# Gate logits of the last batch from the raw residual, undivided exponents, and a second bank for a value product

### Which function is being tuned?

```python
# third: cross attention, 16 heads
x = x + tanh(g_xattn[1]) * cross_attention(layernorm(x), ctx)
# fourth: mixture of 64 experts, 8 for each token
x2 = layernorm(x)                       # (x - mean) / sqrt(var + 1e-5)
logits = x2 @ gate_w.T
probs = softmax(logits)
top_w, top_i = top_k(probs, 8)
pos = place of each choice within its expert, in order of tokens
xg[expert, pos] = x2                    # at most 128 rows for an expert
y = (silu(xg @ w_gate) * (xg @ w_up)) @ w_down
x = x + tanh(g_ffn[1]) * sum over the 8 choices of top_w * y
```

### Which lines change?

For the last batch, the transposes take the residual tile itself, and the norm's scale enters in the exponent (and in the maximum). The gate's columns are centred once, early, for all batches, so that the mean drops out. For all batches the eight are chosen on exponents before division, and the weights are divided afterwards. The value product of the last unit but one goes to the queries' bank, and the last three output products stand behind the next value product in TensorE's order.

```diff
@@ -262,7 +262,7 @@
         bank = lambda k, n=1: ps[:, 512 * k:512 * (k + n)]
 
 
-        S_PS, Q_PS, PT_PS, PV_PS = bank(0), bank(1)[:, 0:L], bank(2), bank(3)[:, 0:L]
+        S_PS, Q_PS, PT_PS = bank(0), bank(1)[:, 0:L], bank(2)
         AO, Y, M7, RT = bank(4), bank(5), bank(7), bank(6)
 
         ld_ctx, ld_ctx2, ld_in, ld_small, ld_x, ld_kv = (sem("ld_ctx"), sem("ld_ctx2"), sem("ld_in"), sem("ld_small"),
@@ -383,6 +383,9 @@
             if b < NB - 1:
                 return b, ((i, 0), (i, 1))
             return b, ((2 * (i % 8), i // 8), (2 * (i % 8) + 1, i // 8))
+
+
+        pv_place = lambda t: bank(1 if t == NU - 2 else 3)[:, 0:L]
 
         def ao_place(b, a):
 
@@ -848,7 +851,7 @@
             def pv_evac(t):
                 act.wait_ge(pv_ps, t + 1)
                 wait(act, ao_ps, t - 1)
-                act.activation(attT[t % 2], PV_PS, ACT.Copy).then_inc(att_sb, 1)
+                act.activation(attT[t % 2], pv_place(t), ACT.Copy).then_inc(att_sb, 1)
 
             def rT_evac(b, h):
                 k = 2 * b + h
@@ -859,7 +862,7 @@
             def rexp(b, h):
                 act.wait_ge(rmax_done, 2 * b + h + 1)
                 act.activation(rp[:, h], RT[:, DM:DM + NE], ACT.Exp, bias=rsm[:, h, 0:1],
-                               accum_out=rsm[:, h, 1:2]).then_inc(rexp_done, 1)
+                               scale=1.0 if b < NB - 1 else rmv[:, h, 2:3], accum_out=rsm[:, h, 1:2]).then_inc(rexp_done, 1)
 
             for s in range(4):
                 decay(s)
@@ -1202,9 +1205,12 @@
             def pv(t):
                 b = t // NH
                 pe.wait_ge(pT_sb, t + 1)
-                wait(pe, att_sb, t)
+                if t == NU - 2:
+                    pe.wait_ge(q_sb, NU)
+                else:
+                    wait(pe, att_sb, t if t < NU - 2 else t - 1)
                 for c in range(2):
-                    ins = mm(PV_PS, ctxn[:, 2 * b + c], pT[t % 2][:, c], c == 0, c == 1)
+                    ins = mm(pv_place(t), ctxn[:, 2 * b + c], pT[t % 2][:, c], c == 0, c == 1)
                 ins.then_inc(pv_ps, 1)
 
             def att_out(t):
@@ -1222,17 +1228,23 @@
 
             def r_turn(b, h):
                 k = 2 * b + h
-                pe.wait_ge(rec_done, k + 1)
+                if b < NB - 1:
+                    pe.wait_ge(rec_done, k + 1)
+                else:
+                    pe.wait_ge(x3_done, k - NB + 2)
                 wait(pe, rexp_done, k)
                 if h == 0 or b == NB - 1:
                     wait(pe, pos_used, k)
                 if k == 0:
                     pe.wait_ge(dbu_done, NS)
                 for c in range(ND):
-                    ins = pe.transpose(RT[:, c * P:(c + 1) * P], rec[:, k % 4, c * P:(c + 1) * P], ident[:, :])
+                    src = rec[:, k % 4] if b < NB - 1 else xres[:, k, :]
+                    ins = pe.transpose(RT[:, c * P:(c + 1) * P], src[:, c * P:(c + 1) * P], ident[:, :])
                 ins.then_inc(rT_ps, 1)
 
             def logits(b, h):
+                if b + h == 0:
+                    pe.wait_ge(scale_done, 1)
                 pe.wait_ge(rT_sb, 2 * b + h + 1)
                 for c in range(ND):
                     ins = mm(RT[:, DM:DM + NE], xTr[:, c], gateT[:, c], c == 0, c == 1)
@@ -1267,7 +1279,7 @@
                 for h, at in tail_at(k, 0):
                     if at == 2:
                         logits(NB - 1, h)
-                if 0 <= t - 4 < NU:
+                if 0 <= t - 4 < NU - 3:
                     att_out(t - 4)
                 if k + 2 < LATE:
                     state_rows(k + 2)
@@ -1275,6 +1287,8 @@
                     state_rows(k + 1)
                 if 0 <= t - 3 < NU:
                     pv(t - 3)
+                if NU - 3 <= t - 4 < NU:
+                    att_out(t - 4)
                 b, hop = hop_at(k, 1)
                 if b is not None:
                     mlp(b, hop)
@@ -1286,7 +1300,9 @@
                 elif k == 9:
                     pe.wait_ge(wabs_done, 2)
                     pe.wait_ge(consts, 7)
-                    mm(bank(2)[:, 0:2], ones[:, :], wsc[:, 0:2], True, True).then_inc(wsum_ps, 1)
+                    for c in range(ND):
+                        mm(bank(2)[:, NE:2 * NE], ones[:, :], gateT[:, c], c == 0, c == 1)
+                    mm(bank(2)[:, 0:2], ones[:, :], wsc[:, 0:2], True, True, skip_group_check=True).then_inc(wsum_ps, 1)
                 elif k == 13:
                     w2_turn()
                 elif k == 14:
@@ -1466,6 +1482,9 @@
                 link(dve.memset(wsc[:, 8:9], ROUND))
                 link(dve.memset(wsc[:, 11:12], -ROUND))
                 dve.wait_ge(wsum_ps, 1)
+
+                link(dve.scalar_tensor_tensor(out=gateT[:, :, :], in0=bank(2)[:, NE:2 * NE].unsqueeze(1).to_broadcast([P, ND, NE]),
+                                              scalar=-1.0 / DM, in1=gateT[:, :, :], op0=ALU.mult, op1=ALU.add))
                 link(dve.tensor_scalar(wsc[:, 2:4], bank(2)[:, 0:2], 1.0 / (DM * HID), EPS, ALU.mult, ALU.max))
                 dve.reciprocal(wsc[:, 4:6], wsc[:, 2:4]).then_inc(scale_done, 1)
                 dve.wait_ge(tanh_done, 1)
@@ -1611,14 +1630,18 @@
 
             def rmax(b, h):
                 dve.wait_ge(lg_ps, 2 * b + h + 1)
-                dve.tensor_reduce(rsm[:, h, 0:1], RT[:, DM:DM + NE], AX.X, ALU.max, negate=True).then_inc(rmax_done, 1)
+                ins = dve.tensor_reduce(rsm[:, h, 0:1], RT[:, DM:DM + NE], AX.X, ALU.max, negate=True)
+                if b == NB - 1:
+                    link(ins)
+                    dve.wait_ge(rstd4_done, b + h + 1)
+                    ins = dve.tensor_scalar(rsm[:, h, 0:1], rsm[:, h, 0:1], rmv[:, h, 2:3], None, ALU.mult)
+                ins.then_inc(rmax_done, 1)
 
             def choose(b, h):
 
                 top_i, top_w = rec[:, (2 * b + h) % 4, DM:DM + TOPK], rec[:, (2 * b + h) % 4, DM + TOPK:DM + 2 * TOPK]
                 dve.wait_ge(rexp_done, 2 * b + h + 1)
-                link(dve.reciprocal(rsm[:, h, 2:3], rsm[:, h, 1:2]))
-                link(dve.tensor_scalar(rp[:, h], rp[:, h], rsm[:, h, 2:3], None, ALU.mult))
+                wait(dve, dispatched[b % 2], 16 * 2 * TOPK * (b // 2))
                 dve.sem_inc(go, 1)
                 link(dve.max(top_w, rp[:, h]))
                 dve.sem_inc(go, 1)
@@ -1633,6 +1656,12 @@
                 wait(dve, pos_ps, 2 * b + h - 1)
                 dve.tensor_reduce(fl[:, h], oh[:, h].rearrange("p (k e) -> p e k", k=TOPK), AX.X, ALU.add
                                   ).then_inc(fl_done, 1)
+
+            def weights(b, h):
+
+                top_w = rec[:, (2 * b + h) % 4, DM + TOPK:DM + 2 * TOPK]
+                link(dve.reciprocal(rsm[:, h, 2:3], rsm[:, h, 1:2]))
+                dve.tensor_scalar(top_w, top_w, rsm[:, h, 2:3], None, ALU.mult)
 
             def place(b, h):
 
@@ -1679,6 +1708,8 @@
                         rmax(NB - 1, h)
                     if at == 4:
                         one_hot(NB - 1, h)
+                        norm4(NB - 1, (h,))
+                        weights(NB - 1, h)
                     if at == 6:
                         place(NB - 1, h)
                         slots(NB - 1, h)
@@ -1715,8 +1746,6 @@
                     dve.wait_ge(mn_ps, NKV)
                     dve.memset(cum, 0.0).then_inc(cum_done, 1)
                 for h, at in tail_at(k, 1):
-                    if at == 1:
-                        norm4(NB - 1, (h,))
                     if at == 3:
                         choose(NB - 1, h)
                 for b, at in route_at(k):
@@ -1730,6 +1759,7 @@
                         choose(b, at // 2 - 1)
                     if at in (4, 6):
                         one_hot(b, at // 2 - 2)
+                        weights(b, at // 2 - 2)
                     if at in (5, 7):
                         place(b, at // 2 - 2)
                         slots(b, at // 2 - 2)
```

### Where does the old version spend its time?

How to read it: one execution, slowest core, us unless ns; L and a number is a source line. 1 busy time by engine, 2 the same in 40 slices (tenths; PEclk the granted TensorE clock), 3 DMA queues, 4 the chain that set the end, 5 groups by cost and what they waited for, 6 DMA issues and landing times. The chain is left out here.

```text
span 636.4 us, 10808 instructions
## 1 busy us (share of the span) xinstructions
PE 524.8 (82%) x2660; PEld 402.1 (63%) x2660; DVE 449.8 (71%) x1390; ACT 364.0 (57%) x991; POOL 284.6 (45%) x289
## 2 busy tenths in 40 slices
PE   6965788778899999999989999998821999999600
PEld 4521354445678887778878789987611888888400
DVE  4838987776969789787676585575540688888658
ACT  3969775644879778695656856654410445455200
POOL 1514644435675456664047137017424355655500
PEclk9976598988899999999999999998965999999955
DMA  7313666654532023300982039202195358987395
GB/s 252 92 53 74 196 186 197 172 169 169 171 100 100 19 83 100 99 2 17 308 234 81 2 91 363 86 18 100 70 277 187 95 163 266 289 284 219 107 382 212
DMA packets 88602, 96.74 MB, mean 152 GB/s; under 512 B 7234, under 2 KB 80602, under 8 KB 87530
## 3 DMA queue, kind: packets, MB, share of 16 engines
q1 hardware_dynamic: 77498, 75.66, 39.3%
q0 software_dynamic: 6144, 17.34, 7.4%
q10 hardware_dynamic: 4912, 3.17, 1.8%
HBM read 60.20 MB, written 35.78 MB: 151 GB/s over the span
## 5 line engine op out<-in xcount | busy, mean ns | idle before, releaser
L955 PE MATMUL ps<-big 128*128 128x256 f32 (+6 forms) x1864 | 435.5, 374 | 35.6 <-DVE ps L1453 13.3
L955 PEld LDWEIGHTS ps<-big 128*128 128x128 f32 (+2 forms) x1864 | 301.0, 183 | 124.6 <-DVE ps L1453 30.8
L595 POOL TENSOR_TENSOR big<-big 128x512 f32<-128x512 f32 x64 | 87.1, 1362 | 126.8 <-DVE big L1462 101.9
L630 POOL DMA_INDIRECT dispatched<-big x64 | 62.5, 976 | 82.7 <-DVE big L1658 48.5
L659 POOL DMA_INDIRECT expert_out<-big x64 | 61.4, 959 | 55.7 <-issue 42.4
L845 ACT ACTIVATE big<-big 128x256 f32<-128x256 f32 x128 | 57.9, 502 | 43.9 <-DVE big L1581 43.5
L1570 DVE CUSTOM_DVE_ANT_0 big<-ps,big 128x256 f32<-128x256 f32 x128 | 48.9, 418 | 36.0 <-PE ps L955 33.2
L834 ACT ACTIVATE big<-big 128x256 f32<-128x256 f32 x128 | 63.4, 499 | 2.6 <-DVE big L1570 2.0
L752 ACT ACTIVATE big<-big 128x255 f32<-128x255 f32 x128 | 56.9, 498 | 2.0 <-issue 1.0
L935 ACT ACTIVATE big<-ps 128x256 f32<-128x256 f32 x64 | 24.5, 383 | 40.8 <-PE ps L1315 40.6
L955 PE MATMUL ps<-big,ident 128*128 128x512 f32 x68 | 47.0, 781 | 0.4
(11 more groups left out here) (198 smaller groups left out, 645.0 us busy)
## 6 DMA issues: line engine op xcount, KB each, us to landing
dispatched<-initrec SPq DMA_DIRECT2D x8, 1092.0 KB, 9.0
big<-dispatched SPq DMA_DIRECT2D x32, 273.0 KB
big<-state_rows SPq DMA_DIRECT2D x16, 512.0 KB, 5.4
expert_out<-zeros SPq DMA_DIRECT2D x8, 1024.0 KB, 7.5
big<-in_L_ffn_w_gate SPq DMA_DIRECT2D x32, 256.0 KB, 5.3
big<-in_L_ffn_w_up SPq DMA_DIRECT2D x32, 256.0 KB, 5.6
big<-in_L_ffn_w_down SPq DMA_DIRECT2D x32, 256.0 KB, 5.4
big<-expert_out SPq DMA_DIRECT2D x3, 2048.0 KB, 13.8
```

Of the source, the lines that this page charges most:

```text
L595: pool.tensor_tensor(place, hst[s % 2], c_row(s), ALU.mult).then_inc(prod_done, 1)
L630: pool.indirect_dma_start(xg_dram, bass.IndirectOffsetOnAxis(loc[:, (2 * b + h) % 4, i:i + 1], 0), rec[:, (2 * b + h) % 4, :], None).then_ ...
L955: mm = lambda o, a, b, s, e, **k: pe.matmul(o, a, b, start=s, stop=e, **k)
```

### How long did it take before?

| | us |
|---|---|
| median of 3 runs | 639.83 |
| lowest and highest | 636.65, 640.09 |
| the profiled execution's own time | 638.09 |
| its span | 636.4 |
| DVE, PE, ACT, POOL busy in the span | 449.8, 524.8, 364.0, 284.6 |

### Did it help?

Faster: a run takes 1.1% less time than it did.

| | us |
|---|---|
| before, median of 6 runs (lowest, highest) | 639.96 (636.65, 642.13) |
| after, median of 6 runs (lowest, highest) | 632.91 (631.51, 633.75) |
| ratio after / before, 95% interval | 0.9891 (0.987 to 0.9911) |
| profiled executions' own times | 638.09, 633.35 |
| their spans | 636.4, 631.6 |

What follows compares the result with a forecast made beforehand. No engine was taken as full where the change acts; the last batch's serial route was taken to bound the kernel. Terms 2.5 + 2.9 + 0.6 - 0.4 = 5.6 us gave 634.2 us, between 631.0 and 637.5.

Steps and rivals of the forecast that it cites:

- The place: Last batch's two-tile serial route, then the second tile's eight dispatches, ends last; a microsecond taken off should reach the end.
- The stall at the first tile: TensorE waits 2.53 us for VectorE's normalised rows before the residual transposes; reading the raw residual saves 2.5 us.
- The second tile's exponent: Its start moves from 468.02 to about 465.15, then limited by GpSimd's reciprocal deviation: 2.9 us earlier.
- the bank's 1.5 us: Last attention units: two banks for the value products bring the last residual some 1.5 us sooner, not added separately.
- The division: Second tile, ahead of the choice of eight: reciprocal and division leave this stretch, saving 0.6 us.
- Centring: Scan stage: centring the gate adds one 128x128 VectorE operation and two small products, costing at most 0.4 us.
- The way it could have been slower: Earlier dispatches run into the last twelve experts' weight loads, so records land later: some 642 us; slower by over 0.5%, chance 0.03.

### Why was the prediction right in its path, and where its terms were off?

The main cause of the measured 7.05 us is that the last batch's logits no longer wait for the norm. With only that (and the centred gate) the kernel takes 634.64 us against 639.96 us, and with only that undone it takes 639.58 us, 0.9995 of the kernel before. At the first tile this took away the wait itself and a stretch behind it in which TensorE's granted clock was 0.50; at the second it took the norm off the way to the exponent.

**The place.** It was said that the last batch's route ends last and that what it loses reaches the end. That held: the route, from the first tile's residual to the experts' first transposes, became 7.45 us shorter in the traces and the kernel 7.05 us faster by the medians; the stretch behind it showed no dependence on the route (145.37 to 146.96 us in seven kernels).

**The stall at the first tile, priced at 2.5 us.** The wait was named rightly, but the term was too small. Its price was TensorE's idle time ahead of the transposes, 2.53 us. Putting the norm back ahead of the logits costs 3.63 us at this tile, and the raw residual alone wins 3.49 us there. What the sum left out is TensorE's clock. In the kernel before, the granted clock was 1.00 (2.4 GHz) up to 438 us, 0.50 (1.2 GHz) from there to 441 us, right behind the idle time, and 1.00 again from 442 us. With the norm put back it falls in the same way; with the raw residual it stays at 1.00. In the kernel before the four products behind the transposes took 1.91 us, where they now take 1.13 us, and the four transposes behind those took 1.06 us, where they now take 0.60 us. Counted from the residual, the tile's own transposes now start 2.70 us sooner, but its logits' products 3.69 us sooner. So about 1 us of this tile's gain is not the wait itself but the slower work behind it. The first tile as a whole gave 3.88 us; by the run with the division put back, 0.41 us of that is the division.

**The second tile's exponent, priced at 2.9 us, with the bank's 1.5 us inside it.** The stretch from the first tile's first dispatch to this exponent shrank by 3.01 us. That the two do not add up was shown as well, and the bank's part of the 3.01 us is only 0.24 us: with the value products back in one bank, the last residual comes 1.78 us later, the exponent 0.24 us later, and the median is 633.02 us against 632.91 us. The reason is GpSimd's place in line. It issues the first tile's eight dispatches until 461.16 us and starts the second tile's deviation at 461.19 us, though VectorE's statistics were done at 459.55 us. TensorE's two steps on this way became shorter too (transposes 0.44 us in place of 0.69 us, logits 0.66 us in place of 1.12 us; the granted clock was 1.00 there, and 0.50 from 466 us on in the kernel before), but with the last value products in two banks that only left a longer wait for GpSimd.

**The division, priced at 0.6 us at the second tile.** The term was mis-sized in both directions. From the exponent to the choice the second tile gained 0.37 us. The exponent, whose scale is now a column of values, takes 0.40 us where it took 0.31 us, and the choice starts 0.17 us after its sum is read out where the reciprocal had started at once. By the Trainium skill, ScalarE: Activation LUTs, section What ACT_TABLE_LOAD costs, each operand that is a pointer to one value for each partition adds about 93 ns to an activation; the trace agrees with its 0.09 us. Putting the division back costs 0.45 us there. It costs another 0.41 us at the first tile, which the sum left out.

**Centring, priced at 0.4 us against.** It costs nothing that shows: the kernel before with the centring alone takes 640.83 us against 640.91 us. The operation is 0.29 us, and the stretch from scan to scan stays 3.91 us against 3.92 us before, because the operation fell into a wait of VectorE for GpSimd.

**The way it could have been slower.** The earlier dispatches did not run into the weight loads to any harm: the weight loads moved forward too (the first issue is at 458.38 us, and was at 462.59 us), and from the second tile's first dispatch to the experts' first transposes it takes 14.45 us in place of 14.64 us.

So the stretches of the route gave 3.88 us up to the first tile's first dispatch, 3.01 us to the second tile's exponent, 0.37 us to its choice and 0.19 us at the end, 7.45 us in all. The sum of 5.6 us fell short by the first tile's part (3.9 us in place of 2.5 us, with the clock and the division there left out) and by the centring's 0.4 us, and the division's term at the second tile was 0.2 us too large.

### What carries over to other kernels?

When an engine runs in order and waits inside a shared stream, its own idle time need not be all that the wait costs: here 2.53 us of idle time cost 3.63 us, because TensorE's granted clock was 0.50 in place of 1.00 right behind it. Read the distance between two units of the stream, and the granted clock behind the gap. When two inputs meet at one operation, speed up the later one only; here 1.8 us won on the residual ended at an operation whose other input stood behind eight dispatches. An algebraic move (centre the weights once, scale after the product) can take a whole normalisation off a serial path without removing any of its work.

### What had not been expected of the hardware

A tiny VectorE product of 128x1 had a record of 0.90 us before and of 0.57 us with the centring ahead of it, where its neighbours of the same width take 0.15 to 0.16 us. In the three traces of before, after and the centring alone it ends with GpSimd's 128x512 product: at 69.46 us and 69.45 us before, at 72.06 us and 72.04 us after, at 71.71 us and 71.69 us with the centring alone. A record's duration can thus hold a wait for another engine, and an operation placed ahead of it, as the 0.29 us centring was, can be free. By the Trainium skill, SBUF — State Buffer, section SBUF: two separate sides, GpSimd and a VectorE operation with two SBUF inputs share one port pair, which whoever starts first holds for its whole instruction. The trace agrees with those ends, 0.01 to 0.02 us apart, and the product does have two SBUF inputs; the centring, which reads PSUM beside SBUF, ran its 0.29 us while GpSimd's product was under way.
